# One of three one-hot matrices moves from VectorE to ScalarE in the value stage of a graph network

## What was changed

The third one-hot of a group (chunk index AV - 1) is made by ScalarE in two passes over 500 columns: `away = |node number - edge's node|`, and then `oh = relu(1 - away)`, which is one where the two are equal and zero elsewhere, as all are whole numbers. The negated nodes are kept in a tile `minus`, of which one column is the bias of the first pass. Each relu waits on a semaphore for its own distance pass, and there is one buffer `away`. ScalarE makes the one-hot of the next group before it evicts the bank of the present one. VectorE makes two one-hots a group, and TensorE waits on a semaphore of its own for the third. Some semaphores on which nothing waits are also merged into one per stage.

```diff
+        away = sb("away", [P, N])
+        minus = sb("minus", [P, CH])
...
         @block.scalar
         def _(act):
             act.sem_inc(a_kept, FREE)
+            act.activation(minus[:, :], s.src_f[:, :], ACT.Copy, scale=-1.0).then_inc(minus_ready, 1)
+            act.wait_ge(minus_ready, 1)
+
+            def one_hot(r, t, u):
+                g = t * BUFV + u
+                n = r * GV + g
+                act.wait_ge(oh_act_ready, n)
+                nc.scalar.activation(away[:, :], s.iota_n[:, :], ACT.Abs, bias=minus[:, ds(g * AV + AV - 1, 1)]).then_inc(away_ready, 1)
+                act.wait_ge(a_done, n + 1)
+                act.wait_ge(away_ready, n + 1)
+                nc.scalar.activation(oh[u][:, AV - 1, :], away[:, :], ACT.Relu, bias=1.0, scale=-1.0).then_inc(oh_act_ready, 1)
+
+            def keep(r, t, u):
+                n = r * GV + t * BUFV + u
+                act.wait_ge(a_done, n + (FREE + 1))
+                act.wait_ge(sum_done, n + 1)
+                nc.scalar.activation(At[u][:, :], s.ps[u][:, 0:N], ACT.Copy).then_inc(a_kept, 1)
+
+            def step(r, t, last=False):
+                for u in range(BUFV):
+                    if not last or u + 1 < BUFV:
+                        one_hot(r, t + (u + 1) // BUFV, (u + 1) % BUFV)
+                    keep(r, t, u)
+
+            one_hot(0, 0, 0)
             act.wait_ge(shifted, 1)
...
             with act.Fori(0, rounds(act)) as r:
-                with act.Fori(0, STEPSV) as t:
-                    for u in range(BUFV):
-                        n = r * GV + t * BUFV + u
-                        act.wait_ge(a_done, n + (FREE + 1))
-                        act.wait_ge(sum_done, n + 1)
-                        nc.scalar.activation(At[u][:, :], s.ps[u][:, 0:N], ACT.Copy).then_inc(a_kept, 1)
+                with act.Fori(0, STEPSV - 1) as t:
+                    step(r, t)
+                step(r, STEPSV - 1, True)
+                one_hot(r + 1, 0, 0)
...
                 for c in range(AV):
-                    pe.wait_ge(oh_ready, n * AV + c + 1)
+                    if c < AV - 1:
+                        pe.wait_ge(oh_ready, n * (AV - 1) + c + 1)
+                    else:
+                        pe.wait_ge(oh_act_ready, n + 1)
...
             def one_hot(r, t, u):
                 g = t * BUFV + u
                 ve.wait_ge(a_done, r * GV + g + 1)
-                for c in range(AV):
+                for c in range(AV - 1):
                     nc.vector.tensor_scalar(oh[u][:, c, :], s.iota_n[:, :], s.src_f[:, ds(g * AV + c, 1)], None, ALU.is_equal).then_inc(oh_ready, 1)
```

More of the change, by code:

```diff
@@ L511, in stage_edges0 @@
         round_done = sem("round_done")
[L512 to L515, removed]
+        waited = sem("waited_stage_edges0")
         block = ctx.enter_context(nc.Block())
@@ L551, in _ @@
                 sp.wait_ge(s.ea_in[2], r * 80 + 96)
-                sp.sem_inc(waited_sp, 1)
+                sp.sem_inc(waited, 1)
                 sp.wait_ge(s.ea_in[3], r * 64 + 80)
-                sp.sem_inc(waited_sp, 1)
+                sp.sem_inc(waited, 1)
                 sp.wait_ge(round_done, r + 1)
@@ L644, in _ @@
             pe.wait_ge(ones_ready, 4)
-            pe.sem_inc(waited_pe, 1)
+            pe.sem_inc(waited, 1)
             with pe.Fori(0, rounds(pe)) as r:
@@ L741, in _ @@
             act.sem_inc(hid_done, 2)
-            act.sem_inc(waited_act, 1)
+            act.sem_inc(waited, 1)
             with act.Fori(0, rounds(act)) as r:
@@ L1004, in stage_scores @@
         starts_read = sem("starts1_read")
[L1005 to L1008, removed]
+        waited = sem("waited_stage_scores")
         block = ctx.enter_context(nc.Block())
@@ L1250, in stage_values @@
         oh_ready = sem("oh2_ready")
+        oh_act_ready = sem("oh2_act_ready")
+        minus_ready = sem("minus_ready")
+        away_ready = sem("away_ready")
         z_pool_ready = sem("z_pool_ready")
@@ L1261, in stage_values @@
         starts_read = sem("starts_read")
-        waited_ve = sem("waited2_ve")
-        waited_pl = sem("waited2_pl")
-        waited_sp = sem("waited2_sp")
+        waited = sem("waited_stage_values")
         dl3_moved = sem("dl3_moved")
@@ L1311, in _ @@
                 pl.wait_ge(maskv_ready, r + 1)
-                pl.sem_inc(waited_pl, 1)
+                pl.sem_inc(waited, 1)
                 with pl.Fori(0, STEPSV) as t:
@@ L1442, in _ @@
                 ve.wait_ge(maskv_ready, r + 1)
-                ve.sem_inc(waited_ve, 1)
+                ve.sem_inc(waited, 1)
                 with ve.Fori(0, STEPSV - 1) as t:
```

## The computation

```python
q = (x @ Wq + bq).reshape(n, H, C)      # n = 500, H = 8 heads, C = 32
k = (x @ Wk + bk).reshape(n, H, C)
v = (x @ Wv + bv).reshape(n, H, C)
...
alpha = (q[dst] * key_j).sum(-1) / math.sqrt(C)
alpha = jax.nn.softmax(alpha, axis=0)
out = v[src] * alpha[:, :, None]
out = jax.ops.segment_sum(out, dst, num_segments=n)
return out.reshape(n, H * C) + bias
```

## Baseline

| | |
|---|---|
| time, median of 3 runs | 457.4 us (456.0 to 457.61) |
| the profiled execution's own time | 455.98 us |
| span in its profile | 454.2 us |
| VectorE, one-hots, line 1415 | x135, 87.2 us, mean 698 ns |
| GpSimd, Z, line 1274 | x88, 67.6 us, mean 789 ns |
| TensorE, matmuls of line 1361 | x264, 72.0 us, mean 410 ns |
| from 342 to 428 us of the span (86 us) | VectorE 86.00, TensorE 78.71, GpSimd 60.34, ScalarE 22.08 us busy, granted TensorE clock 1.00 |

### Its profile

How to read it: one execution, slowest core, us unless ns; L and a number is a source line. 1 busy time by engine, 2 the same in 40 slices (tenths; PEclk the granted TensorE clock), 3 DMA queues, 4 the chain that set the end, 5 groups by cost and what they waited for, 6 DMA issues and landing times. The chain is left out here.

```text
span 454.2 us, 8462 instructions
## 1 busy us (share of the span) xinstructions
PE 349.6 (77%) x2399; PEld 262.5 (58%) x2399; DVE 330.5 (73%) x585; ACT 86.4 (19%) x159; POOL 247.0 (54%) x279
## 2 busy tenths in 40 slices
PE   0408985998999947559999889995057999999975
PEld 0205764877777826459878777883034555555545
DVE  2837744687414056448999999997689999999961
ACT  1111421444212111001111111110122232222220
POOL 1344777677775020062777777777048676767500
PEclk9965967999899985859999999999559999999995
DMA  6256587435142031363666666664100000000001
GB/s 157 90 149 216 139 230 235 152 93 163 25 162 22 1 104 35 99 206 86 183 192 183 195 189 197 193 190 100 16 12 4 14 18 15 14 14 14 14 9 45
DMA packets 31165, 47.41 MB, mean 104 GB/s; under 512 B 12190, under 2 KB 19371, under 8 KB 31016
## 3 DMA queue, kind: packets, MB, share of 16 engines
q1 hardware_dynamic: 22734, 32.25, 23.4%
q0 software_dynamic: 6592, 13.97, 12.2%
q10 hardware_dynamic: 1818, 0.94, 0.8%
HBM read 44.21 MB, written 2.93 MB: 104 GB/s over the span
## 5 line engine op out<-in xcount | busy, mean ns | idle before, releaser
L1075 POOL DMA_INDIRECT qg<-qtab,idx x88 | 86.4, 982 | 64.4 <-ACT idx L1088 28.0
L574 POOL DMA_INDIRECT mg<-mtab,src_i x74 | 79.2, 1071 | 30.5 <-issue 25.9
L1415 DVE TENSOR_SCALAR oh<-iota_n,src_f 128x500 fp32r<-128x500 f32 x135 | 87.2, 698 | 0.0
L1274 POOL TENSOR_TENSOR Z<-aparts,maskv 128x256 fp32r x88 | 67.6, 789 | 34.9 <-PE psum L1361 25.7
L1361 PE MATMUL psum<-oh,Z 128*128 128x500 f32 x264 | 72.0, 410 | 12.3 <-DVE Z L1274 12.3
L1361 PEld LDWEIGHTS psum<-oh,Z 128*128 128x128 f32 x264 | 47.3, 192 | 44.8 <-DVE oh L1415 33.1
L1123 PE MATMUL psum<-kwe,st 128*128 128x256 f32 x264 | 62.6, 385 | 8.3 <-DMA st<-in_ea 6.5
L789 DVE TENSOR_TENSOR X<-hid,maskw 128x792 f32<-128x792 f32 x33 | 31.6, 981 | 42.1 <-ACT hid L725 28.2
L1123 PEld LDWEIGHTS psum<-kwe,st 128*128 128x128 f32 x264 | 48.1, 190 | 20.2 <-DVE st L1145 10.4
L1111 PE MATMUL psum<-QT,ohT 125*128 125x256 f32 x352 | 48.1, 297 | 10.2 <-DVE ohT L1152 10.2
L1111 PEld LDWEIGHTS psum<-QT,ohT 125*128 125x128 f32 x352 | 45.9, 199 | 11.2 <-DVE ohT L1152 10.7
(11 more groups left out here) (181 smaller groups left out, 346.7 us busy)
## 6 DMA issues: line engine op xcount, KB each, us to landing
ea<-in_ea SPq DMA_DIRECT2D x13, 768.0 KB, 16.4
rows<-dst_d SPq DMA_DIRECT2D x33, 128.0 KB, 3.1
st<-in_ea SPq DMA_DIRECT2D x33, 128.0 KB, 3.6
Tbd<-in_Tbd SPq DMA_DIRECT2D x1, 2176.0 KB
srows<-src_d SPq DMA_DIRECT2D x1, 1750.0 KB
qg<-qtab,idx POOLq DMA_INDIRECT x88
vwin<-vtab SPq DMA_DIRECT2D x44, 32.0 KB
vec<-in_vecs SPq DMA_DIRECT2D x2, 625.0 KB
```

Of the source, the lines that this page charges most:

```text
L574: pl.indirect_dma_start(mg[k % 2][:, q * 4 + c, :], None, mtab, bass.IndirectOffsetOnAxis(s.src_i[:, at:at + 1], 0))\
L1075: pl.indirect_dma_start(qg[v][:, c, :], None, qtab, bass.IndirectOffsetOnAxis(idx[p][:, at:at + 1], 0))\
L1274: return eng.tensor_tensor(Z[u][:, c, :, :].rearrange("p k (f w h) -> p (k f) w h", f=PAIRS, h=2), weights.unsqueeze(2).to_broadcast([P, H ...
L1415: nc.vector.tensor_scalar(oh[u][:, c, :], s.iota_n[:, :], s.src_f[:, ds(g * AV + c, 1)], None, ALU.is_equal).then_inc(oh_ready, 1)
```

## Forecast, written ahead of the run

VectorE's 2.23 us a value-stage group was to give way to TensorE and ScalarE, both about 2.0, taken as 2.03: 8.4 us over some 42 groups plus 1.5 at the start, 457.4 - 9.9 = 447.5 us, between 443.0 and 453.0.

## On the chip

The kernel now needs 2.6% less time.

The kernel after took 444.86 us (median of 4 runs, 444.51 to 445.65) against 456.72 us before (4 runs of the same series): a ratio of 0.9738 with a 95% interval of [0.9705, 0.9772], 11.9 us less. The profiled execution has a span of 443.5 us, 10.7 less than the one before.

The account below looks back on a forecast made before the run.

Parts of the forecast that it names:

- VectorE's contention with GpSimd: Value stage: three one-hots' 1.97 us a group shrink to 1.25 without GpSimd, so part is contention with its two Z.
- VectorE's rest: Value stage: without one one-hot (0.66 us at most, about 0.42 with GpSimd idle), VectorE keeps 1.6 to 1.85 us a group.
- TensorE: Value stage, next limit: twelve matmuls 2.97 us plus value matmuls 1.02, 3.99 us for two groups, 2.00 a group.
- the step that failed: ScalarE's three passes in the value stage: 0.68 + 0.68 + 0.59 = 1.95 us a group, 2.0 with a short wait.
- collisions between two engines of equal pace: Value stage: TensorE and ScalarE, both at about 2.0 us a group, collide now and then, so 2.03 is taken.
- The start: First groups of the value stage, where VectorE is slowest: about 1.5 us more gain.
- The rival: ScalarE's passes strictly one after another, 0.35 us a group instead of 0.05: 2.3 us a group, 460.5 us; slower 0.07.
- the sum: Whole kernel: 0.20 us on some 42 groups is 8.4 us, plus about 1.5 at the first groups: 9.9 us less.

## Looking back

### Why the prediction was right in direction and range, and which of its terms missed

The prediction was 447.5 us (443.0 to 453.0), faster; 444.86 us were measured, 11.9 us less than before where 9.9 were forecast. Of the 2.6 us between the two times 0.7 come from the time before (457.4 us taken, 456.72 measured with the kernel after); the rest lies in the terms below.

**The main cause.** In the value stage VectorE needed 2.23 us for a group of 128 x 3 edges, and that was the time of a group. With one of the three one-hots (128 x 500 comparisons that VectorE made for each group) moved to ScalarE, VectorE needs about 1.89 and TensorE, with 1.96, sets the time: 3.93 us for two groups instead of 4.46. TensorE closes every two groups with 16 small matmuls by values, here called value matmuls; between the first and the 20th of these, 38 groups, that is 9.5 us, and in the groups ahead of them 2.3 us came on top. In the first groups VectorE still sets the pace, 4.54 and 4.11 us for the first two pairs behind the first value matmuls. That TensorE is the limit is shown from four sides: with one more one-hot taken from VectorE the loop stayed at 3.93 us for two groups (443.18 us), with ScalarE's new passes left out it stayed (446.07 us), with SyncE's loads made cheap it stayed (443.84 us), and with one of a group's six matmuls of 500 columns left out it fell to 3.78, with VectorE busy throughout (445.88 us in all, for a reason told below).

**VectorE's contention with GpSimd: right.** The prediction read from the last groups before, where GpSimd was idle, that a part of VectorE's 1.97 us for three one-hots is GpSimd's doing. With GpSimd's work left out in the kernel before, three one-hots took 1.26 us, a whole group on VectorE 1.50 us when it waited for nothing, and the kernel 445.35 us, as fast as with the one-hot moved. The difference, 2.23 - 1.50 = 0.73 us a group, is 0.37 us for each of the two Z (small matrices of weights) that GpSimd makes for a group. The Trainium skill, SBUF — State Buffer, "Who interferes with whom", says that VectorE and GpSimd share a pair of ports, which one of them holds for a whole instruction, and counts tensor_scalar in its two-port modes among those that take it. The traces agree that the two contend: one-hots follow each other at 0.39 us alone and at about 0.76 while GpSimd works. That the ports are the place of it, no run here shows.

**VectorE's rest: just above the range.** 1.6 to 1.85 us a group were forecast (2.23 less 0.42 is 1.81, and 1.85 was written). With five matmuls of a group TensorE no longer limits, and VectorE sets 3.78 us for two, 1.89 a group. Taking one of three one-hots away saves 0.34 us of 2.23, near the 0.39 of a one-hot alone and not the 0.66 taken as the most: GpSimd's two Z stay, and part of the time that they cost falls on VectorE's own Z instead, whose mean rose from 412 to 650 ns. VectorE ended only 0.07 us a group below TensorE, so the miss stayed without effect by a small margin.

**TensorE: mechanism right, size 0.03 us a group too high.** The prediction took 2.97 us for twelve matmuls, which is the duration to a modelled end, and added 1.02 for the value matmuls: 3.99 for two groups. From start to start the twelve take 2.90, so it is 3.93 in the trace, 0.06 less for two groups. Over 38 groups that is 1.2 us.

**ScalarE: the step that failed.** The prediction gave its three passes of a group (distance, relu and the copy of the bank) 0.68 + 0.68 + 0.59 us and a wait, 2.0 in all, and then added 0.03 for collisions between two engines of equal pace. The distance pass, with its bias from a tile, took 0.70 us, but the relu, whose bias and scale are constants, 0.62 instead of 0.68, and passes overlap by about 0.1 us in all: a cycle of 1.79 us. ScalarE stood 0.17 us below TensorE, and no collision showed: with its two new passes left out the pace stayed at 3.93 us for two groups. The 0.03 us given for collisions are 1.1 us over 38 groups. The Trainium skill, ScalarE: Activation LUTs, "What ACT_TABLE_LOAD costs", gives 186 ns + 0.833 ns per element with immediate scale and bias, 93 ns more for an operand by pointer and an overlap of 93 ns between passes; that is an estimate of 0.60 and 0.70 us for 500 elements, near the 0.62 and 0.70 measured.

**The start: too small.** 1.5 us were given for the first groups, where GpSimd works without a pause and slows every instruction of VectorE; 2.3 us were measured to the first value matmuls, as a group of VectorE took 3.02 us there before and 2.27 after. The loop gave 9.5 us for a forecast 8.4. Together that is 1.9 us more than forecast, as much as the medians show (11.9 for 9.9, 2.0 more). The two profiled spans differ by 10.7 us, as the first matmuls of the value stage came 0.9 us later and its end took 0.2 us more.

**The rival didn't come about.** A slower kernel was to follow from passes of ScalarE strictly one after another, 2.3 us a group. They take 1.79, and the wait between distance and relu is 0.10 us.

**What the sum left out.** SyncE reads a row number from SBUF ahead of each window of values and then issues the load: 1.96 us a window, one for each group, just TensorE's new pace. It did no harm beyond the last window, as the loads start ahead: with all windows loaded from a fixed row the pace stayed and only the end came 1.25 us earlier. But it ends what more can be gained: with five matmuls of a group the loop gained 2.1 us and the kernel took 445.88 us, no less. TensorE waited 2.82 us for the last window, and behind that wait the granted clock was 0.50 (1.2 GHz) from 426 to 430 us, where it was 0.95 in the kernel after; from the last value matmuls to the end it took 18.5 us for 16.4. With the windows loaded from a fixed row as well the kernel took 440.62 us.

### What to carry to other kernels

Ahead of moving work off the limiting engine, write down the pace of every engine and queue of the loop, from start to start and not from sums of durations: here five of them (TensorE 1.96, SyncE's queue 1.96, VectorE 1.89, ScalarE 1.79 and, with two Z of 0.76 us, as twenty in a row took 15.15, GpSimd 1.51 us a group) lay within a quarter, and with VectorE's 2.23 us relieved the slowest of them gave the new time. A busy share near 100% doesn't name the limit where two engines draw out each other's instructions: VectorE stayed at 61.65 of 62 us without being in the chain. Where two engines contend, price the contention in the stretch where one of them is idle.

### What the hardware showed unexpectedly

An issue queue can be a limit with hardly any bytes moved (17 GB/s here): reading one row number on SyncE took 0.63 us and a window with it 1.96 us, while loads from a fixed row followed each other at about 0.65 us until they waited for their buffers (the first four took 2.65 us to issue, for 6.55 with the row number read). The read is only 0.63 of those 1.3 us of difference; what the rest is, no run separates. The Trainium skill, DMA: Bandwidth & Descriptors, "Latency and other measured facts", puts the floor of a `tensor_load` at about 600 ns. The median of 630 ns agrees, but the shortest of the 44 took 273 ns, below that floor.
